# Five units of embeddings picked by one-hot matmuls in place of four, with the gathers spread and fewer rounds added on GpSimd

### Which function is being tuned?

```python
e = jnp.stack([tbl_f[ids[:, f]] for f in range(40)], axis=1)      # (512, 40, 64)
vi, vj = e[:, i_idx, :], e[:, j_idx, :]                             # 780 pairs
viW = jnp.einsum('bpd,pde->bpe', vi, W)                             # W: (780, 64, 64)
z = jnp.einsum('bpe,bpe->bp', viW, vj)                              # (512, 780)
h = jnp.concatenate([z, dense_ctx], axis=1)                         # dense: (512, 16)
h = jnp.maximum(h @ W_top1 + b_top1, 0.0)                           # 796 -> 512
h = jnp.maximum(h @ W_top2 + b_top2, 0.0)                           # 512 -> 256
y = h @ W_top3                                                      # 256 -> 1
```

### What does the change do?

The fields 29 and 32 join those that are picked by one-hot, so five units are picked and 15 are gathered (120 indirect DMAs in place of 128). The first 18 gathers wait for nothing; the others are spread evenly, each group released by the count of products made, so that a unit is gathered 8 products ahead of its transposes. The transposes of the last six units are tied to the rounds that use them: of units 16 to 19 they move from the duos 92, 96, 104 and 112 to 116, 120, 148 and 152. While gathers are left, only odd rounds are added: the rounds 25, 27, ... 35, and then every round from 36 to 47, 18 in all, in place of all 23 from 25 to 47. Buffers for the fifth unit's one-hots and parts are borrowed from the tiles of the later weights.

```diff
-GATHERED_FIRST = 24
+GATHERED_FIRST = 18
...
-HOT_FIELDS = [2, 3, 4, 12, 17, 24, 27, 28]
+HOT_FIELDS = [2, 3, 4, 12, 17, 24, 27, 28, 29, 32]
...
         for r in range(self.quad_start[0] + 2, len(self.rounds)):
-            if self.is_quad(r) and self.gather_after[-1] <= ROUND * (r + 1):
+            gathers = any(after >= ROUND * r for after in self.gather_after)
+            if self.is_quad(r) and (not gathers or r % 2):
                 self.added.append(r)
 
     def gather_times(self):
         parts = 2 * CHUNKS
-        after = [0] * GATHERED_FIRST + list(range(1, parts * (UNITS - HOT_UNITS) - GATHERED_FIRST + 1))
-        for u in range(HOT_UNITS + GATHERED_FIRST // parts, UNITS):
-            assert after[parts * (u + 1 - HOT_UNITS) - 1] + GATHER_LEAD <= self.transposed_at(u)
+        after = [0] * GATHERED_FIRST
+        at, g = 0, GATHERED_FIRST
+        while g < parts * (UNITS - HOT_UNITS):
+
+            steps = [((max(0, self.transposed_at(u) - GATHER_LEAD) - at) / (parts * (u + 1 - HOT_UNITS) - g), u)
+                     for u in range(HOT_UNITS + g // parts, UNITS)]
+            step, u = min(steps)
+            for n in range(parts * (u + 1 - HOT_UNITS) - g):
+                after.append(1 + int(at + step * n))
+            at, g = max(0, self.transposed_at(u) - GATHER_LEAD), parts * (u + 1 - HOT_UNITS)
         return after
...
         if u >= PAIRED:
-
-            gathered = 2 * CHUNKS * (u + 1 - HOT_UNITS) - GATHERED_FIRST + GATHER_LEAD
-            return max(ROUND * -(-gathered // ROUND), self.transposed_at(u - 1) // ROUND * ROUND + ROUND)
+            return ROUND * (self.first_round(u) - 2 + u % 2)
...
         hot += [x[:, u, :].bitcast(BF16) for u in range(HOT_UNITS, UNITS)]
+        hot += [w1[:, b, :].bitcast(BF16) for b in range(NBLK - 1)]
...
-        hot_last = [zT[:, 2 + u, :].bitcast(BF16) for u in range(HOT_UNITS)]
+        hot_rest.append(w2[:, :, :].rearrange("p (s k) n -> p s (k n)", s=2))
+        hot_last = [zT[:, 2 + u, :].bitcast(BF16) for u in range(NBLK - 3)] + [w1[:, NBLK - 1, :].bitcast(BF16)]
...
-        hot_ps = [y_ps[:, 2, 0, :], y_ps[:, 2, 1, :], y_ps[:, 1, 0, :], t_ps[:, :]][4 - HOT_UNITS:]
+        hot_ps = [y_ps[:, 2, 0, :], y_ps[:, 2, 1, :], y_ps[:, 1, 0, :], y_ps[:, 1, 1, :], t_ps[:, :]]
...
                 for q in chunks:
-                    nc.vector.tensor_scalar(hot[per_lane * u + q], hot_ids_sb[u], lane_rows_sb[:, q:q + 1], None,
+                    n = per_lane * u + q
+                    if n == len(hot):
+
+                        dve.wait_ge(hot_picked, 1)
+                    nc.vector.tensor_scalar(hot[n % len(hot)], hot_ids_sb[u], lane_rows_sb[:, q:q + 1], None,
                                             ALU.is_equal).then_inc(hot_ready, 1)
```

More of the change, by code:

```diff
@@ L208, in dlrm_tower @@
         hot_rest = [x_quad[:, 2 * u:2 * u + 2, :] for u in range(QUADS)] + [zT[:, 0:2, :]]
-        hot_last = [zT[:, 2 + u, :].bitcast(BF16) for u in range(HOT_UNITS)]
-        assert HOT_UNITS * per_lane <= len(hot) and HOT_UNITS <= len(hot_rest) and 2 + HOT_UNITS < NBLK
+        hot_rest.append(w2[:, :, :].rearrange("p (s k) n -> p s (k n)", s=2))
+        hot_last = [zT[:, 2 + u, :].bitcast(BF16) for u in range(NBLK - 3)] + [w1[:, NBLK - 1, :].bitcast(BF16)]
+        assert HOT_UNITS * per_lane <= len(hot) + per_lane
+        assert HOT_UNITS <= len(hot_rest) and HOT_UNITS <= len(hot_last)
+        assert PROD_SLOTS // 2 <= PROD_SLOTS - HOT_UNITS - -(-HOT_UNITS // 2)
         h1 = [prod[:, m // 2, m % 2, :] for m in range(M1)]
@@ L486, in pick_rows @@
                     last = nc.tensor.matmul(hot_ps[u][s * DIM:(s + 1) * DIM, :], weights,
-                                            hot[per_lane * u + q][:, s * BATCH:(s + 1) * BATCH],
+                                            hot[(per_lane * u + q) % len(hot)][:, s * BATCH:(s + 1) * BATCH],
                                             start=q == 0 and part == 0,
```

### Where does the old version spend its time?

How to read it: one execution, slowest core, us unless ns; L and a number is a source line. 1 busy time by engine, 2 the same in 40 slices (tenths; PEclk the granted TensorE clock), 3 DMA queues, 4 the chain that set the end, 5 groups by cost and what they waited for, 6 DMA issues and landing times.

```text
span 324.3 us, 4219 instructions
## 1 busy us (share of the span) xinstructions
PE 314.3 (97%) x1708; PEld 116.3 (36%) x1708; DVE 247.9 (76%) x235; ACT 61.0 (19%) x99; POOL 235.8 (73%) x178
## 2 busy tenths in 40 slices
PE   3999999999999999999999999999999999989996
PEld 1464333333333333333333333333333333323441
DVE  4996987787887878877778799999999999940000
ACT  0214310600100510003781454000000000000022
POOL 3788777777777776665566999999999999950000
DMA  6971323223248232321322212211222000000000
GB/s 150 354 229 20 92 61 92 60 61 92 61 133 310 58 92 55 86 61 50 84 62 59 74 32 65 65 55 43 67 65 56 1 2 0 0 2 5 11 0 0
DMA packets 14451, 23.22 MB, mean 72 GB/s; under 512 B 3553, under 2 KB 4577, under 8 KB 14306
## 3 DMA queue, kind: packets, MB, share of 16 engines
q1 hardware_dynamic: 7842, 13.96, 15.0%
q0 software_dynamic: 4096, 4.20, 6.2%
q10 hardware_dynamic: 2496, 4.81, 4.4%
HBM read 22.83 MB, written 0.00 MB: 70 GB/s over the span
## 4 chain that ended last, share of the span: by engine, by line
PE 66%; POOL 28%; DVE 2%; DMA 1%; POOLq 1%; issue 0%; ACT 0%; ACTq 0%
PE y_ps L545 32%; POOL prod L330 28%; PE z_ps L566 15%; PE y_ps L576 5%; PE y_ps L486 4%; PE t_ps L521 3%; PE y_ps L615 2%; PE t_ps L576 2%; PE t_ps L486 2%; DMA lane_rows_sb<-lane_rows 1%; DVE prod L473 1%; DVE prod L421 1%; POOLq L174 1%; PE y_ps L621 1%; DVE x_quad L428 0%
## 5 line engine op out<-in xcount | busy, mean ns | idle before, releaser
L545 PE MATMUL y_ps<-x,w 64*128 64x512 f32 x780 | 183.5, 605 | 0.1
L314 POOL DMA_INDIRECT gathered<-in_tbl,ids_sb x128 | 128.6, 1005 | 51.6 <-issue 30.3
L473 DVE TENSOR_TENSOR prod<-y_ps,x 128x1024 f32<-128x1024 f32 x89 | 103.3, 1217 | 27.3 <-PE y_ps L545 25.7
L473 DVE TENSOR_TENSOR prod<-y_ps,x_quad 128x1024 f32<-128x1024 f32 x96 | 110.7, 1217 | 5.6 <-PE y_ps L545 3.8
L330 POOL TENSOR_TENSOR prod<-prod 128x1024 f32<-128x1024 f32 x46 | 107.0, 2373 | 0.3
L545 PEld LDWEIGHTS y_ps<-x,w 64*128 64x128 f32 x780 | 70.0, 186 | 103.0 <-issue 77.4
L566 PE MATMUL z_ps<-prod,select 128*32 128x512 f32 x596 | 74.5, 600 | 1.3 <-POOL prod L330 1.3
L566 PEld LDWEIGHTS z_ps<-prod,select 128*32 128x32 f32 x596 | 14.5, 108 | 54.2 <-issue 38.3
L358 ACT COPY x<-t_ps 128x512 f32<-128x512 f32 x17 | 10.0, 586 | 106.5 <-PE t_ps L521 101.7
L379 ACT COPY x_mix<-x 64x512 f32<-64x512 f32 x40 | 24.7, 617 | 0.7
L385 ACT COPY zT<-z_ps 128x512 f32<-128x512 f32 x6 | 3.5, 586 | 104.6 <-PE z_ps L566 104.6
(11 more groups left out here) (34 smaller groups left out, 64.9 us busy)
## 6 DMA issues: line engine op xcount, KB each, us to landing
w<-w_rows SPq DMA_DIRECT2D x48, 256.0 KB, 2.7
gathered<-in_tbl,ids_sb POOLq DMA_INDIRECT x128, 2.5
w<-w_rows ACTq DMA_DIRECT2D x1, 1792.0 KB
prod<-in_tbl ACTq DMA_DIRECT2D x6, 256.0 KB, 8.2
prod<-hot_ids SPq DMA_DIRECT2D x4, 256.0 KB, 6.4
prod<-in_tbl ACTq DMA_DIRECT2D x4, 128.0 KB, 3.1
w<-w_rows ACTq DMA_DIRECT2D x1, 512.0 KB
w<-w_rows SPq DMA_DIRECT2D x1, 192.0 KB, 2.3
```

Of the source, the lines that this page charges most:

```text
L314: nc.gpsimd.indirect_dma_start(gathered[:, slot, c, s * DIM:(s + 1) * DIM], None, tables[f][:, :], bass.IndirectOffsetOnAxis(ap=ids_sb[:, ...
L473: nc.vector.tensor_tensor(prod[:, d % PROD_SLOTS, :, :], y_ps[:, d % DUO_SLOTS, :, :], factor, ALU.mult).then_inc(prod_ready, 1)
L545: last = nc.tensor.matmul(y_ps[:, d % DUO_SLOTS, half, :], w[rows, r % W_SLOTS, d % ROUND, :], x[rows, units[half], :], start=True, stop=True)
```

### What were the times without the change?

| | before |
|---|---|
| median of 3 runs | 326.74 us (326.08 to 328.2) |
| the profiled execution's own time | 326.19 us |
| span of its trace | 324.3 us |
| TensorE busy | 314.3 us (97%) |
| VectorE busy | 247.9 us (76%) |
| GpSimd busy | 235.8 us (73%) |
| ScalarE busy | 61.0 us (19%) |
| granted TensorE clock | 1.00 in every stretch |
| chain that ended last | TensorE 66%, GpSimd 28% (its adds) |

### What was expected?

TensorE was taken to bound the kernel where the change acts, with VectorE also at its limit in added rounds. 5.7 - 0.7 + 4.3 = +9.3 us, taken as +8.8 for slack: 335.5 us, range 331.5 to 338.5.

### What happened to the run time?

Change in run time: +2.6%.

| | before | after |
|---|---|---|
| median of 10 runs | 326.44 us (326.06 to 329.74) | 335.49 us (335.39 to 336.1) |
| ratio | | 1.0257, 95% interval 1.0227 to 1.0287 |
| the profiled execution's own time | 326.19 us | 335.68 us |
| span of its trace | 324.3 us | 333.8 us |

The account below looks back on a forecast made before the run.

Parts of the forecast that it names:

- TensorE bounds the rounds: Rounds without adding: TensorE has no gaps, 5.49 us each; added rounds: 4.63 us, with TensorE and VectorE both at their limit.
- The fifth picked unit: Before the first interaction: one more one-hot unit occupies TensorE like the fourth, 5.68 us, costing about +5.7 us.
- The transposes that go: On TensorE in front of a round: the newly picked unit no longer needs its transposes, -0.66 us.
- Five rounds taken back: Rounds 25 to 35, only odd ones added: five rounds return from 4.63 to 5.49 us on TensorE, +4.3 us.
- The spread gathers and late transposes: Fewer, later gathers release no wait that TensorE shows; the last four units' transposes only move to later rounds; no term.
- The 0.5 us of slack that was taken off: Whole kernel: some of +9.3 us may be lost in slack between engines and GpSimd's lighter end load; +8.8 us taken.
- The way to the other side: Added rounds cost TensorE well under 4.63 us, VectorE's pace hides rounds and late transposes: about 329 us; within 1%, chance 0.08.

### Why was the prediction right?

**The main cause.** The kernel became 9.05 us slower since TensorE, which sets the pace in both places, got more work: one more unit to pick before the first interaction, which alone (five units picked, all else as before) made the kernel 5.44 us slower (331.87 against 326.43 us), and five rounds that GpSimd no longer adds, in which TensorE makes 16 sums in place of 8, which alone made it 4.7 us slower (331.15 us). The two medians add to 10.2 us, against 9.05 measured together; each has an interval of some 1.7 us or more to either side, so they agree. The traces say it more sharply. From the first interactions to those of the last round (three duos, of up to four in a round) TensorE takes 253.57 us with 23 added rounds, whether four or five units are picked, and 257.85 to 257.87 us with 18, whatever else is changed: 4.3 us for the five rounds. Ahead of that stretch, the interactions start at 29.23, 29.58 and 29.80 us in the three kernels that pick four units and at 34.84, 35.06 and 35.07 us in the three that pick five: 5.45 us on average for the pick.

**TensorE bounds the rounds.** The prediction read this from start times: rounds follow each other by 5.49 us without adding and by 4.63 us with it, and it took VectorE to be at its limit beside TensorE in the added ones. With VectorE's products and GpSimd's adds of these rounds cut to half the columns, the rounds kept 4.63 us and the alternating pairs 10.12 us. TensorE's own work alone makes that time. That VectorE's own pace came within 0.01 us of it (eight products in 9.24 us, 4.62 us for a round's four) was a coincidence; whose limit the 4.63 us of the added rounds were was told by the run with the lighter VectorE.

**The fifth picked unit, +5.7 us predicted.** The trace has the first interaction 5.61 us later (34.84 against 29.23 us), TensorE picking the last unit without a gap ahead of it. With this part alone the delay was 5.83 us in its trace, at the first interactions and at the last duos alike, and the medians differ by 5.44 us. The size was right: nothing between those two points waits less for having been delayed.

**The transposes that go, -0.7 us predicted.** The prediction took one unit's transposes as time that TensorE gets back. This term was wrong; it is worth 0. In the kernel before they stood among the first twelve duos, where VectorE, making its products without a gap, set the pace: from its first product to its thirteenth 14.93 us passed in either kernel, with these transposes or without. The whole stretch of interactions shows the same, 253.57 us with four units picked and with five. A row of the stretch in which TensorE is full was used for a stretch in which it isn't.

**Five rounds taken back, +4.3 us predicted.** Five times 5.49 - 4.63 = 0.86 us. Alone the whole time grew by 4.7 us, and with the spread gathers and late transposes as well by 4.05 us (330.48 us); in both traces the stretch of interactions grew by 4.30 us, so the term was right, and the medians differ by what lies outside that stretch. In the changed kernel a pair of rounds takes 10.11 us, of which VectorE works 9.24 and waits 0.87 for TensorE.

**The spread gathers and late transposes.** The prediction gave them nothing, and they are worth nothing: the stretch of interactions took 257.87 us with them and without, and the medians, 330.48 and 331.15 us, agree within their intervals. GpSimd waits 60.6 us for its gathers' turns in place of 16.5, on an engine that had the time. A transposed unit costs TensorE 0.59 us wherever it stands in a full stretch: behind one, an added round took 5.22 us in place of 4.63.

**The 0.5 us of slack that was taken off.** The sum was 9.3 us, and 8.8 were forecast for slack and for GpSimd's lighter load at the end. What GpSimd gave back is 0.14 us (its last add is waited for 1.18 us in place of 1.32). In the traces the lag is 9.89 us at the last duos, 9.76 us at ScalarE's last copy (331.60 against 321.84 us) and 9.5 us at the end; the last 0.3 us lie behind all computing, and no run tells why.

**Luck in the number.** That the forecast of 335.5 us met 335.49 is in part luck. The 0.7 us for the transposes and the allowance of 0.5 us were both taken off; without them the sum is 10.0 us, and the lag that the rounds and the pick left at the last duos was 9.89. That 9.05 us were measured between the medians has other reasons: the 0.14 and 0.3 us at the end, and the ten runs before, which reach from 326.06 to 329.74 us and lift their median; between the lowest times it is 9.33 us. And the forecast started from 326.74 us, the median of three runs, which came out at 326.44 with ten.

**The way to the other side**, about 329 us, was that TensorE's own cost of an added round is well under 4.63 us, so that VectorE's pace would hide the rounds taken back. The run with half the columns shows that it is 4.63.

**Where TensorE's time goes.** In the run with half the columns, weight loads of the interactions follow each other by 0.43 us, which for eight of them makes 3.44 us, but a round's interactions take 3.64 us; eight sums take 0.99 us and sixteen 1.86, so that some 0.1 us of them doesn't grow with their number. About 0.3 us of each round lies at the two changes between interactions and sums. The Trainium skill, on the page "TensorEngine Tiling (Array Packing)", section "Key Properties", says that changing the tiling mode drains TensorE. The trace agrees with that in the place of the loss, as the interactions use tiles of 64 rows and the sums tiles of 32 columns; no run here changed the tiling alone, so the cause of the 0.3 us stays open.

### What carries over to other kernels?

Where an engine is full, work moved in time is worth nothing and only work that disappears counts: count what a change adds to that engine, stage by stage, with durations from the stage in which it stands, and ask of each piece whether the same engine is full there. In this kernel transposes that were moved cost the same in a later round, and those that were taken away from a stretch paced by VectorE gave nothing back. Where two engines run at the same pace, starts and waits can't say which one sets it; make the other one lighter and look whether the pace moves. And measure a term between two fixed pieces of work in the traces: that stretch repeated here to 0.02 us, where whole times of kernels with the same rounds differed by 0.7 us.

### What did the runs show of the hardware?

The interactions and sums of an added round took TensorE 4.63 us with a fully loaded VectorE and with one that worked 0.69 us per product in place of 1.22. The estimate of 4.4 us, from weight loads of the interactions that follow each other by 0.43 us, was too low by 0.2 us, since a round's interactions take 3.64 us and not eight times 0.43; part of that passes at the change to the sums, which begin 0.96 us after the last interaction's load where two steps make 0.86.
